# Two tiles a round copied column by column on ScalarE from a turned message table in SBUF, root kept in DRAM

**Profile.** How to read it: one execution, slowest core, us unless ns; L and a number is a source line. 1 busy time by engine, 2 the same in 40 slices (tenths; PEclk the granted TensorE clock), 3 DMA queues, 4 the chain that set the end, 5 groups by cost and what they waited for, 6 DMA issues and landing times. The chain is left out here.

```text
span 4188.1 us, 61264 instructions
## 1 busy us (share of the span) xinstructions
PE 2247.4 (54%) x5738; PEld 1054.8 (25%) x5738; DVE 1587.5 (38%) x4251; ACT 80.6 (2%) x153; POOL 3107.4 (74%) x3285
## 2 busy tenths in 40 slices
PE   6566566665555545555855555554555555555530
PEld 4233232332222212222732222221222222222210
DVE  7666677765322222222522222222222222222224
ACT  2000000000000000000300000000000000000000
POOL 5777777777777777776767777777777777777766
PEclk8776777667665676665866666666666566666655
DMA  4333333333333333333233333333333333333322
GB/s 138 97 90 99 91 99 100 92 100 92 96 99 90 99 96 90 99 89 90 75 85 90 99 96 89 99 95 93 91 99 99 92 99 90 98 99 90 99 75 72
DMA packets 225599, 394.91 MB, mean 94 GB/s; under 512 B 107803, under 2 KB 124950, under 8 KB 225174
## 3 DMA queue, kind: packets, MB, share of 16 engines
q0 software_dynamic: 104448, 160.64, 18.2%
q10 hardware_dynamic: 41784, 160.46, 9.8%
q1 hardware_dynamic: 78942, 70.24, 5.9%
HBM read 222.53 MB, written 168.53 MB: 93 GB/s over the span
## 5 line engine op out<-in xcount | busy, mean ns | idle before, releaser
L443 POOL DMA_INDIRECT rows<-y_table,idx x3060 | 2890.1, 944 | 954.3 <-issue 908.3
L597 PE MATMUL pair_a<-rows,ident 128*128 128x384 f32 x1496 | 1054.6, 801 | 1679.7 <-DMA rows<-y_table,idx 1679.6
L849 DVE SCALAR_TENSOR_TENSOR run_rows<-run_rows,mask,pair_a 128x96 f32<-128x96 f32 x2992 | 937.8, 313 | 2364.9 <-PE pair_a L597 2077.7
L593 PE MATMUL pair_a<-w_edge,ea_sb 128*128 128x384 f32 x1496 | 989.6, 759 | 8.9 <-DMA ea_sb<-edge_attr_t 4.5
L597 PEld LDWEIGHTS pair_a<-rows,ident 128*128 128x128 f32 x1496 | 324.7, 269 | 2413.9 <-DMA rows<-y_table,idx 2407.4
L593 PEld LDWEIGHTS pair_a<-w_edge,ea_sb 128*128 128x128 f32 x1496 | 411.5, 291 | 281.1 <-issue 234.7
L827 DVE TENSOR_TENSOR hot_p<-ps_iota,dst_p 128x512 bf16<-128x512 f32 x391 | 267.8, 685 | 20.5 <-issue 20.3
L443 POOL DMA_INDIRECT agg<-run_table,end_row x200 | 194.2, 971 | 63.3 <-issue 60.3
L827 DVE TENSOR_TENSOR hot_c<-ps_iota,dst_c 128x400 bf16<-128x400 f32 x391 | 220.2, 563 | 0.0
L615 PE MATMUL ps_count<-hot_c,hot_p 128*128 128x100 bf16 x1564 | 154.1, 255 | 39.4 <-DVE hot_c L827 38.1
L615 PEld LDWEIGHTS ps_count<-hot_c,hot_p 128*128 128x128 bf16 x1564 | 129.1, 126 | 174.2 <-issue 91.6
(11 more groups left out here) (105 smaller groups left out, 511.4 us busy)
## 6 DMA issues: line engine op xcount, KB each, us to landing
run_table<-run_rows ACTq DMA_DIRECT2D x170, 768.0 KB
single<-y_table SPq DMA_DIRECT2D x4352, 0.4 KB
single<-y_table ACTq DMA_DIRECT2D x4352, 0.4 KB
rows<-y_table,idx POOLq DMA_INDIRECT x3060
ea_sb<-edge_attr_t SPq DMA_DIRECT2D x170, 256.0 KB, 2.9
run_table<-run_rows ACTq DMA_DIRECT2D x34, 576.0 KB
ea_sb<-edge_attr_t SPq DMA_DIRECT2D x34, 192.0 KB
y_table<-y_sb SPq DMA_DIRECT2D x25, 192.0 KB, 1.9
```

Of the source, the lines that this page charges most:

```text
L443: return pool.indirect_dma_start(out=dst, out_offset=None, in_=table, in_offset=bass.IndirectOffsetOnAxis(ap=index, axis=0))
L593: pe.matmul(ps_msg[bank][:, 0:TPB * D], ea_sb[g % 3][:, b - FIRST[g], :], w_edge[k][:], start=True, stop=False)
L597: mm = pe.matmul(ps_msg[bank][:, 0:w], ident[:], rows[s][:, 0:gathered_tiles(b), :].rearrange("p t d -> p (t d)"), start=False, stop=b not ...
L849: dve.scalar_tensor_tensor(out=run_rows[r][:, slot, :], in0=last, scalar=mask[:, bass.ds(n * TPB + j, 1)], in1=ps_msg[msg_bank(b)][:, j * ...
```

**Starting point.**

- time, median of 3 runs: 4202.54 us (4197.92 to 4203.76)
- profiled execution, its own time: 4189.91 us
- span of its profile: 4188.1 us
- GpSimd busy: 3107.4 us (74%)
- TensorE matmul busy: 2247.4 us (54%)
- VectorE busy: 1587.5 us (38%)
- ScalarE busy: 80.6 us (2%)
- DMA, mean rate: 94 GB/s

**Task.**

```python
def _egnn_conv(x, src, dst, edge_attr, W_msg, W_edge, W_root, b):
    msg = x[src] @ W_msg + edge_attr @ W_edge
    agg = jax.ops.segment_max(msg, dst, num_segments=x.shape[0])
    agg = jnp.where(jnp.isneginf(agg), 0.0, agg)
    return agg + x @ W_root + b
...
h = jnp.maximum(_layernorm(x, axis=-1), 0.0)
c1 = jax.nn.leaky_relu(_egnn_conv(h, src, dst, edge_attr, W1_msg, W1_edge, W1_root, b1))
c2 = jax.nn.leaky_relu(_egnn_conv(c1, src, dst, edge_attr, W2_msg, W2_edge, W2_root, b2))
return x + c2
```

**Modification.**

`y_table` is also brought into SBUF turned (`y_t`: feature by node): in round 0 of each layer SyncE loads it block by block, TensorE transposes it and ScalarE copies it to its place. ScalarE no longer fetches rows by DMA. From round 1 it makes two tiles a round, tile 3 of block 13 and tile 3 of block 22, by 128 one-column copies each, at a column number that it holds in a register; TensorE turns such a tile back within the matmul that adds it. SyncE goes on with its tile row by row, now tile 2 of block 22. In round 0 only SyncE's tile is made singly. GpSimd gathers the rest: 91 tiles in round 0 and 89 in each later one, where it was 90. The SBUF for `y_t` comes from `root`, which now goes to DRAM between the layers and is loaded again, block by block, in the last node stage; it shares its space with `dst_a` and `dst_b`.

```diff
-SINGLY = {22: (BY_SP, BY_ACT)}
+SINGLES = (
+    Single(BY_ACT, 13, 3, (1, 1)),
+    Single(BY_ACT, 22, 3, (1, 1)),
+    Single(BY_SP, 22, 2, (0, 0)),
+)
...
-        root = sb("root", [P, NCOL, D], F32)
+        wide = sb("wide", [P, NBLK * BLOCK], F32)
+        y_t = wide[0:D, :]
...
-                        eng.dma_start(single[q][c + r:c + r + 1, :], y_table[bass.ds(row, 1), :]
-                                      ).then_inc(m.single_loaded[q], 16)
+                        place(q, c + r, node)
...
+                def place_column(q, e, node):
+                    ins = act.activation(single[q][:, e:e + 1], y_t[:, bass.ds(node, 1)], ACT.Copy)
+                    if e == P - 1:
+                        ins.then_inc(m.single_made[q], 1)
...
+                def copy_y_t(a):
+                    act.wait_ge(m.y_turned, a + 1)
+                    act.activation(y_t[:, a * BLOCK:(a + 1) * BLOCK].rearrange("d (p t) -> d t p", t=TPB),
+                                   ps_y_turn[a % 2].rearrange("d (t p) -> d t p", t=TPB), ACT.Copy
+                                   ).then_inc(m.y_t_copied, 1)
...
-                def step(u, g):
-                    rows_of(u, g)
+                def step(u, g, w):
+                    if isinstance(u, int) and u == 0:
+                        if k == 0 and g == 0:
+                            load_first_idx()
+                            act.wait_ge(s_split, SPLIT_STEPS)
+                        for b in blocks_of(g):
+                            for a in y_blocks_at(b):
+                                copy_y_t(a)
+                        if g == NG - 1:
+                            act.wait_ge(m.y_t_copied, NBLK)
+                    columns_part(u, g, w)
                     if g:
                         store(u, g - 1)
...
+                def load_y(a):
+                    wait(sp, m.y_turned, a - 1)
+                    sp.dma_start(agg[a % 2][:].rearrange("p t d -> p (t d)"), y_v[:, a]).then_inc(m.y_loaded[a % 2], 16)
...
+                def turn_y(a):
+
+                    pe.wait_ge(m.y_loaded[a % 2], (a // 2 + 1) * 16)
+                    wait(pe, m.y_t_copied, a - 1)
+                    for t in range(TPB):
+                        mm = pe.transpose(ps_y_turn[a % 2][:, t * P:(t + 1) * P], agg[a % 2][:, t, :], ident[:])
+                    mm.then_inc(m.y_turned, 1)
...
+                def add_single(q, last):
+                    out = ps_msg[msg_bank(SINGLES[q].block)][:, SINGLES[q].tile * D:(SINGLES[q].tile + 1) * D]
+                    if SINGLES[q].by == BY_SP:
+                        return pe.matmul(out, ident[:], single[q][:], start=False, stop=last)
+                    return pe.matmul(out, single[q][:], ident[0:D, 0:D], start=False, stop=last)
...
-                        for t in range(gathered_tiles(b)):
+                        for t in w.tiles[b]:
...
+            def store_root(a, s, u):
+                wait(sp, s_root_copied, a + 1)
+                sp.dma_start(root_table[bass.ds(a, 1)].rearrange("o p f -> (o p) f"),
+                             root_out[s].rearrange("p t d -> p (t d)")).then_inc(s_root_stored[s], 16)
+
+            def load_root(a, s):
+                sp.dma_start(root_in[s].rearrange("p t d -> p (t d)"),
+                             root_table[bass.ds(a, 1)].rearrange("o p f -> (o p) f")).then_inc(s_root_loaded[s], 16)
```

More of the change, by code:

```diff
@@ L1 @@
+from collections import namedtuple
 from contextlib import ExitStack
@@ L22, with __init__, single_in, rounds_of @@
 FIRST = tuple(sum(GROUPS[:g]) for g in range(len(GROUPS)))
+Single = namedtuple("Single", "by block tile first")
 BY_SP, BY_ACT = "sp", "act"
-SINGLY = {22: (BY_SP, BY_ACT)}
-SINGLE_TILES = [(b, TPB - len(e) + q, e[q]) for b, e in sorted(SINGLY.items()) for q in range(len(e))]
+SINGLES = (
[3 more added lines that the diff above has]
+)
+class Rounds:
+    def __init__(self, begin, end, layer, rate, before):
+        self.begin, self.end, self.rate = begin, end, rate
+        self.active = [q for q, s in enumerate(SINGLES) if s.first[layer] <= begin]
+        assert all(s.first[layer] <= begin or s.first[layer] >= end for s in SINGLES)
+        single = {(SINGLES[q].block, SINGLES[q].tile) for q in self.active}
+        self.tiles = [[t for t in range(TPB) if (b, t) not in single] for b in range(SB)]
+        self.slot_sum = [sum(len(self.tiles[b]) for b in range(s, SB, ROW_SLOTS)) for s in range(ROW_SLOTS)]
+        zero = [0] * ROW_SLOTS
+        self.slot_base = [a + (before.end - before.begin) * n for a, n in zip(before.slot_base, before.slot_sum)
+                          ] if before else zero
+    def single_in(self, b):
+        return [q for q in self.active if SINGLES[q].block == b]
+def rounds_of(layer, spans):
+    made = []
+    for begin, end, rate in spans:
+        made.append(Rounds(begin, end, layer, rate, made[-1] if made else None))
+    return made
 ROW_SLOTS = 6
 CHUNK = 8
+ROUNDS_OF = (rounds_of(0, ((0, 1, 2), (1, SUPERS // 2, 2), (SUPERS // 2, SUPERS // 2 + 1, 1), (SUPERS // 2 + 1, SUPERS, 0))),
+             rounds_of(1, ((0, 1, 0), (1, SUPERS, 0))))
 EPS = 1e-5
@@ L62, in build @@
     run_table = nc.dram_tensor("run_table", (JUNK + P, D), F32, kind="Internal").ap()
+    root_table = nc.dram_tensor("root_table", (NBLK, P, TPB * D), F32, kind="Internal").ap()
     x_v = x.rearrange("(a p t) d -> p a (t d)", p=P, t=TPB)
@@ L91, in build @@
         dst_c = sb("dst_c", [P, STEPS], BF16)
-        dst_a = sb("dst_a", [P, STEPS], I32)
-        dst_b = sb("dst_b", [P, STEPS], I32)
+        dst_a, dst_b = (wide[:, i * STEPS:(i + 1) * STEPS].bitcast(I32) for i in range(2))
         dst_seq = sb("dst_seq", [P, STEPS + 2], I32)
         mask = sb("mask", [P, STEPS], F32)
-        same_first = sb("same_first", [P, STEPS], BF16)
+        same_first = dst_p
         iota_row = sb("iota_row", [P, P], F32)
@@ L105, in build @@
         square = [sb(f"square{p}", [P, 2 * TPB, D], F32) for p in range(2)]
+        root_out, root_in = ([v[:, h * TPB:(h + 1) * TPB, :] for v in centered] for h in range(2))
         eps = sb("eps", [P, 1], F32)
@@ L117, in build @@
         rows = [sb(f"rows{s}", [P, TPB, D], F32) for s in range(ROW_SLOTS)]
-        single = [sb(f"single{q}", [P, D], F32) for q in range(len(SINGLE_TILES))]
-        single_idx = [sb(f"single_idx{q}", [1, P], I32) for q in range(len(SINGLE_TILES))]
+        single = [sb(f"single{q}", [P, D] if s.by == BY_SP else [D, P], F32) for q, s in enumerate(SINGLES)]
+        single_idx = [sb(f"single_idx{q}", [1, P], I32) for q in range(len(SINGLES))]
         run_rows = [sb(f"run_rows{r}", [P, GROUPS[0] * TPB, D], F32) for r in range(3)]
@@ L152, in build @@
         ps_c1_t, ps_norm_t = ps_turn
+        ps_y_turn = [pair_b[0:D, b, :] for b in range(2)]
         ps_root = [v[:, 0:TPB * D].rearrange("p (t d) -> p t d", d=D) for v in (ps_count, ps_iota)]
@@ L165, in build @@
         s_junk = sem("junk_rows_cleared")
-        s_single_idx = [sem(f"single_idx_loaded{q}") for q in range(len(SINGLE_TILES))]
+        s_single_idx = [sem(f"single_idx_loaded{q}") for q in range(len(SINGLES))]
+        s_root_stored = [sem(f"root_stored{s}") for s in range(2)]
+        s_root_loaded = [sem(f"root_loaded{s}") for s in range(2)]
         s_fix = sem("fix_steps")
@@ L207, in __init__ @@
                 self.gathered = [sem(f"gathered{k}_{s}") for s in range(ROW_SLOTS)]
-                self.single_loaded = [sem(f"single_loaded{k}_{q}") for q in range(len(SINGLE_TILES))]
+                self.single_made = [sem(f"single_made{k}_{q}") for q in range(len(SINGLES))]
+                self.y_loaded = [sem(f"y_loaded{k}_{s}") for s in range(2)]
+                self.y_turned = sem(f"y_turned{k}")
+                self.y_t_copied = sem(f"y_t_copied{k}")
                 self.messages = sem(f"messages{k}")
@@ L225, in build @@
         FIX_STEPS = 15
+        SPLIT_STEPS = 5
         edges = [Edges(k) for k in range(2)]
@@ L253, in pair_columns, with over_edges @@
             return v[:, bass.ds(j * (2 * TPB), n * TPB)]
[L255 to L276, removed]
+        def over_edges(eng, k, step, between=None):
+            for at, w in enumerate(ROUNDS_OF[k]):
+                if w.end - w.begin == 1:
+                    for g in range(NG):
+                        step(w.begin, g, w)
+                else:
+                    with eng.Fori(w.begin, w.end) as u:
+                        for g in range(NG):
+                            step(u, g, w)
+                if between is not None and at == 2:
+                    between()
         def counted_blocks(u, b, rate):
@@ L287, in blocks_of, with gathers_upto, singles_upto, y_blocks_at @@
             return range(FIRST[g], FIRST[g] + GROUPS[g])
[L289 to L296, removed]
+        def gathers_upto(u, b, w):
+            s = b % ROW_SLOTS
+            here = sum(len(w.tiles[c]) for c in range(s, b + 1, ROW_SLOTS))
```

(152 more changed lines are left out.)

**Forecast.** The prediction took GpSimd's issue of row gathers to bound the edge rounds. From 4202.5 us it took 37.7 for 30 gathers fewer and added 4 for the turning: 4169 us, range 4150 to 4210.

**Effect.** The kernel now needs 0.78% more time.

The changed kernel takes 4241.24 us (median of 4; 4234.18 to 4244.76) against 4203.15 us for the kernel before (4197.92 to 4210.53): a ratio of 1.0078, 95% interval 1.0066 to 1.009. It is slower by 0.8%, where a gain of 34 us was forecast.

The account below looks back on a forecast made before the run.

Parts of the forecast that it names:

- the term for the turning: First round of each layer: 100 transposes a layer and 25 ScalarE copies cost 4 us in both layers together, for late loads.
- The gain: Edge rounds: 30 GpSimd gathers fewer at 1.256 us each save 37.7 us.
- One reading beside the sum: Edge rounds: TensorE waits for gathered rows, and its own matmuls take 801 ns a block.
- the likeliest case: ScalarE's one-column copies: register work runs ahead of the activation, 0.28 us a column, 72 us a round, which hides.
- The strongest way to the other side: ScalarE's one-column copies: register work and activation add up, 0.48 us a column, 123 us a round, about 4550 us; slower 0.18.
- Root through DRAM: Root's trip through DRAM lies beside the end gathers, off the path; no time was put down for it.

**Why the prediction failed.**

The prediction was a gain of 34 us, 4203 to 4169; measured was a loss of 38 us, 4203.15 to 4241.24.

- **Main cause: in round 0 of both layers GpSimd waits for its index lists, which SyncE issues too late: they stand in its queue behind table loads that wait for TensorE and behind its row transfers.** Round 0 grew from 114.9 to 155.0 us in layer 1 and from 112.3 to 149.2 in layer 2, 76.9 us together, 74.4 of it in waits of 5 to 12 us at four borders between groups of blocks, and 2.5 for one gather more in each. With the index lists put ahead of the table loads and row transfers, and no work taken away, round 0 came down to 116.4 and 113.6 us, and the kernel took 4176.92 us. With the table loads moved to ScalarE's queue the whole kernel took 4158.62 us against 4194.62 for the kernel before, in the same comparison; with the row transfers left out of round 0, and their two tiles gathered by GpSimd, it took 4164.47.
- **The step that failed** was the term for the turning: "I give it 4 us in both layers together, for loads that come late". It measured 74.4. The prediction priced the turning by the time of the engines that do it (transposes, copies) and asked whether TensorE had time to spare. For late loads it put down 4 us with no row behind them; it did not ask which queue issues the new loads and what stands behind them. SyncE is hardly seen on the page, but it feeds GpSimd; a load in its queue that waits for TensorE holds up every load behind it. From one index list to the next SyncE took 24.6 us in round 0 (135.02 to 159.63), and then 29.9, where GpSimd issues 16 gathers in 20. Another 7.8 us of the span lie outside the rounds, where the sum had nothing: 4.1 at the start (see the last section) and 3.5 between the layers.
- **The gain was sized right.** 30 gathers fewer at 1.256 us were to give 37.7 us. The 32 later rounds fell from 112.4 to 111.1 us each, 40.4 us, and the two first rounds have one gather more each, 2.5 us: 37.9. Without the late lists the kernel gained 36.0 us in the run with the table loads on ScalarE. One reading beside the sum was off and changed nothing: 801 ns is one matmul instruction, and a block takes two of these and two of 759 ns for the edge term, 3.1 us, still less than the 5.0 us of its four gathers.
- **ScalarE keeps up, as the likeliest case said, and with more room.** The estimate was 0.28 us a column, set by the register work, and 72 us a round. It was too high: eight columns with their register loads start every 1.41 to 1.42 us, 0.18 us each, 45 us of a round of 111, and ScalarE is without a copy for only 0.48 of the 1.41 us. The profile of the changed kernel, ScalarE's timeline:

```profile
2998.65 0.94 ACT L831 ACTIVATE single<-wide 96x1 f32 x8 [0.48 <-issue]
3000.06 0.94 ACT L831 ACTIVATE single<-wide 96x1 f32 x8 [0.48 <-issue]
3001.48 0.94 ACT L831 ACTIVATE single<-wide 96x1 f32 x8 [0.48 <-issue]
```

  Eight copies of 199 ns lie in 0.94 us, so they start (0.94 - 0.199) / 7 = 0.106 us apart and overlap by 93 ns. The Trainium skill (ScalarE: Activation LUTs, What ACT_TABLE_LOAD costs) has 186 ns plus 0.833 ns an element for a plain activation and an overlap of about 93 ns for neighbours; the trace comes near the first (199 ns measured, 187 for one element) and agrees with the second. The strongest way to the other side that was named, ScalarE at 0.48 us a column and 4550 us, did not come about: the loss came by a road that was not on the list.
- **Root through DRAM costs little, as far as the traces show.** From the end of the last edge gather of layer 1 to the first of layer 2 it is 153.5 us before, 157.0 after and 154.5 in the run with the table loads on ScalarE; from the end of the last edge gather to the end of the span 152.7, 152.9 and 153.2. So it is 1 to 4 us in all where the prediction had nothing; no run left the root in SBUF, so that these are the root's is not shown.

**What to carry to other kernels.**

Before a load is put on an engine's queue, look at what stands behind it there: a queue that is taken in order passes on its longest wait to whoever needs the next load, and the engine that issues looks idle on the page. Loads that feed the pacing engine go first, a group ahead; loads that wait for another engine's progress go to a queue with nothing urgent behind them. And the one-time first round of a loop needs a sum of its own: here 2 rounds of 34 lost nearly twice what the other 32 saved.

**What was not expected.**

ScalarE's copy of a turned block into `y_t` takes 1080 ns, where copies of the same 96x512 size from PSUM without the rearrangement take 592 ns. It writes single elements 16 bytes apart. The Trainium skill (SBUF — State Buffer, Door 1: The DMA port swizzle) states that SBUF has lines of 16 bytes and that each access which crosses to a new line pays a penalty; that would fit, but no run here took the stride away. It cost nothing that shows: with these copies in it and the table loads on ScalarE's queue, round 0 of layer 1 took 116.2 us, 1.3 more than before, and its one gather more is 1.25.

The first gather of layer 1 starts at 62.95 us in the changed kernel and at 63.10 to 64.22 in the three other kernels run with the change, against 58.86 in the one profile of the kernel before. The traces show where: in TensorE's granted clock. It fell to the lower of its two levels (1.2 GHz, from 2.4) at some 25 to 26 us in both kernels, after a pause of TensorE of 2.1 us before the change and 2.6 us after it. The kernel before had the higher level back at about 28.5 us, the changed one at about 39. From 30 to 45 us the mean grant was 1.00 before, 0.69 after and 0.52 to 0.68 in the other three. At the lower level 16 projection matmuls took 3.57 us, at the higher 1.92. GpSimd's centering of the nodes ran 0.85 us behind the kernel before at 27 us, and 4.1 us behind at 43. Why the clock stayed down longer is open, and with one profile of the kernel before nothing shows that it belongs to the change.
